# Second phase of a two-phase kernel: the order of the tasks within a step, made anew on four engines

## What was changed

The tasks and their instructions stay the same; the order of the tasks in the `step` functions of GpSimd, VectorE, ScalarE and TensorE of the second phase is another, and `tanh_gate` has one wait more (on the decay factors, `s_wdec`). SyncE's list stays.

```diff
--- before.py
+++ after.py
@@ -934,36 +934,37 @@
                 if pre:
                     mix(n, 0)
                     mix(n, 1)
+                    mix(n, 2)
                 if scan:
                     product(m, 0)
                     product(m, 1)
-                    product(m, 2)
-                    product(m, 4)
-                if post:
-                    gate_output(l, scan)
                 if more:
                     rstd1(p)
                 if scan:
+                    product(m, 2)
+                    product(m, 4)
+                if post:
+                    gate_output(l, scan)
+                if scan:
                     product(m, 5)
                     product(m, 6)
-                if pre:
-                    mix(n, 2)
+                    product(m, 8)
+                if pre:
                     mix(n, 3)
                 if scan:
-                    product(m, 8)
                     product(m, 9)
-                if post:
-                    rstd2(l)
+                if pre:
+                    mix(n, 4)
                 if scan:
                     product(m, 10)
-                if pre:
-                    mix(n, 4)
+                if more:
+                    xa_state(p)
+                if post:
+                    rstd2(l)
                 if scan:
                     product(m, 12)
                     product(m, 13)
                     product(m, 14)
-                if more:
-                    xa_state(p)
 
             run(pool, step)
 
@@ -1185,23 +1186,28 @@
                     prefixes(m)
                     for d in range(2, CH + 1):
                         decay_key(m, d)
-                    decay_rec(m)
+                if post:
+                    wkv_sum(l)
+                if scans:
                     near_products(m, 0)
                     near_products(m, 1)
+                    near_products(m, 2)
+                    near_products(m, 3)
+                    decay_rec(m)
                 if post and at_least(n, 3):
                     finish(later(n, -3))
-                if post:
-                    wkv_sum(l)
+                if pre:
+                    mix(n, 0)
+                if scans:
+                    bonus_value(m)
                 if more:
                     stats1(p)
                 if pre:
-                    mix(n, 0)
                     mix(n, 1)
+                    mix(n, 2)
                 if post:
                     centre(l)
                 if scans:
-                    bonus_value(m)
-                    near_products(m, 2)
                     scan(m)
                     near_values(m, 0)
                     product(m, 3)
@@ -1209,28 +1215,25 @@
                     group_norm(l)
                 if scans:
                     near_values(m, 1)
-                if pre:
-                    mix(n, 2)
-                if scans:
-                    near_products(m, 3)
-                if pre:
-                    mix(n, 3)
-                if scans:
-                    product(m, 7)
-                if post:
-                    residual(l)
-                if scans:
-                    product(m, 11)
-                if post:
-                    stats2(l)
                 if more:
                     apply1(p)
                 if pre:
+                    mix(n, 3)
                     mix(n, 4)
+                if scans:
+                    near_values(m, 2)
+                if post:
+                    residual(l)
+                    stats2(l)
+                if scans:
+                    product(m, 7)
+                if more:
+                    token_shift(p)
                 if post:
                     apply2(l)
                 if scans:
-                    near_values(m, 2)
+                    product(m, 11)
+                    near_values(m, 3)
                 if post:
                     shift2(l)
                 if scans:
@@ -1238,13 +1241,10 @@
                 if post:
                     ffn_input(l, xk2, "ffn_k", s_xk2)
                     ffn_input(l, xr2, "ffn_r", s_xr2)
-                if scans:
-                    near_values(m, 3)
+                if more:
+                    mix_input(p)
                 if pre:
                     gate(n)
-                if more:
-                    token_shift(p)
-                    mix_input(p)
                 if is_batch(l, B - 1):
                     finish(l)
 
@@ -1323,6 +1323,7 @@
 
             def tanh_gate(b):
                 act.wait_ge(s_gmm, count(b, 1, 1))
+                act.wait_ge(s_wdec, count(b, 1, 1))
                 if at_least(b, 1):
                     act.wait_ge(s_g, count(later(b, -1), 1, 1))
                 act.activation(tg[:].rearrange("p c t -> p (c t)"), pre_bank[USE_BANK["g"]][:, 0:CT], ACT.Tanh,
@@ -1429,38 +1430,36 @@
                 if is_batch(l, 0):
                     act.wait_ge(s_setup, 1)
                 if scans:
+                    chunk_keys(m)
+                if pre:
+                    tanh_maa(n)
+                if scans:
+                    chunk_keys_decayed(m)
+                    copy_keys(m)
+                    copy_state(m)
                     spread_decay(m)
-                    copy_state(m)
-                    chunk_keys(m)
-                    chunk_keys_decayed(m)
-                if pre:
-                    tanh_maa(n)
-                if scans:
-                    copy_keys(m)
-                if post:
-                    square(l)
-                if scans:
                     copy_sums(m, 0)
                     copy_sums(m, 1)
                 if pre:
                     tanh_td(n)
                 if post:
+                    square(l)
+                if pre:
+                    decay_rate(n)
+                if post:
                     gn_rstd(l)
+                    gn_affine(l)
                 if pre:
                     copy_value(n)
-                if post:
-                    gn_affine(l)
-                if pre:
-                    decay_rate(n)
-                    decay_factor(n)
                     copy_key(n)
-                if post:
-                    xc_affine(l)
                 if more:
                     xa_affine(p)
-                if pre:
+                if post:
+                    xc_affine(l)
+                if pre:
+                    copy_vtok(n)
                     copy_rec(n)
-                    copy_vtok(n)
+                    decay_factor(n)
                     tanh_gate(n)
                 if post:
                     relu_square(l)
@@ -1684,51 +1683,52 @@
                     maa_first(n)
                 if scans:
                     transpose_keys(m)
+                if pre:
+                    maa_second(n, (0, 1))
+                if scans:
+                    chunk_sums_free(m)
                     bonus(m)
-                if pre:
-                    maa_second(n, (0, 1))
-                if scans:
-                    chunk_sums_free(m)
+                    chunk_sums(m)
+                if pre:
+                    maa_second(n, (2,))
+                    decay_first(n)
                 if post:
                     gn_mean(l)
-                if scans:
-                    chunk_sums(m)
-                if pre:
-                    decay_first(n)
+                if pre:
+                    decay_second(n)
+                if scans:
+                    attend_near(m, 0)
+                    attend_near(m, 1)
                 if post:
                     gn_var(l, scans)
-                if scans:
-                    attend_near(m, 0)
                 if pre:
                     project(n, 1, "wv", s_vmm)
-                    decay_second(n)
-                if scans:
-                    attend_near(m, 1)
-                if pre:
-                    maa_second(n, (2,))
                 if scans:
                     attend_near(m, 2)
+                if pre:
+                    project(n, 2, "wk", s_kmm)
+                if scans:
                     reduce(m, 0)
                 if pre:
                     maa_second(n, (3, 4))
+                if scans:
+                    attend_near(m, 3)
                 if post:
                     project_out(l)
-                if scans:
-                    reduce(m, 1)
-                    attend_near(m, 3)
-                if pre:
-                    project(n, 2, "wk", s_kmm)
-                    project(n, 3, "wr", s_rmm)
-                if post:
-                    transpose_post(l)
-                if pre:
-                    transpose_value(n)
-                if scans:
-                    reduce(m, 2)
                 if more:
                     transpose_x(p)
                 if pre:
+                    project(n, 3, "wr", s_rmm)
+                if scans:
+                    reduce(m, 1)
+                if post:
+                    transpose_post(l)
+                if pre:
```

(89 more changed lines are left out.)

## The computation

```python
xa = _ln(x, ln1_w, ln1_b)
sx = jnp.concatenate([state[:, 1:2] - xa[:, :1], xa[:, :-1] - xa[:, 1:]], axis=1)
xxx = jnp.tanh((xa + sx * maa_x) @ maa_w1).reshape(b, l, 5, DM)
xxx = jnp.einsum('blfd,fde->blfe', xxx, maa_w2)
xm = xa[:, :, None] + sx[:, :, None] * (maa_stack + xxx)
xk, xw, xv, xr, xg = (xm[:, :, j] for j in range(5))
w = jnp.exp(-jnp.exp(time_decay + jnp.tanh(xw @ td_w1) @ td_w2)).reshape(b, l, h, s_)
r = (xr @ Wr.T).reshape(b, l, h, s_)      # k and v likewise
g = jax.nn.silu(xg @ Wg.T)
def step(s, rkvw):
    r_t, k_t, v_t, w_t = rkvw
    a = k_t[..., :, None] * v_t[..., None, :]
    out = jnp.einsum('bhi,bhij->bhj', r_t, u * a + s)
    s = a + w_t[..., :, None] * s
    return (s, out)
_, out = jax.lax.scan(step, s0, rkvw)
...
og = ((og - m) / jnp.sqrt(va + 1e-05)).reshape(b, l, e) * gn_w + gn_b
x1 = x + og * g @ Wo.T
xc = _ln(x1, ln2_w, ln2_b)                # then sx2, xk2, xr2 as above
rr = jax.nn.sigmoid(xr2 @ Wfr.T)
kk = jnp.square(jax.nn.relu(xk2 @ Wfk.T))
return x1 + rr * (kk @ Wfv.T)
```

## Where the time went without the edit

| | |
|---|---|
| time, median of 3 runs | 1564.92 us (1564.41 to 1566.0) |
| profiled execution | 1566.05 us, span 1564.0 us |
| TensorE busy | 1417.6 us, 91% of the span |
| VectorE busy | 924.6 us, 59% |
| ScalarE busy | 719.6 us, 46% |
| GpSimd busy | 469.6 us, 30% |
| mean granted TensorE clock | 0.957 |

### Its profile

One profiled execution on the slowest core, in us unless ns is written; L12 is line 12 of the kernel. 1 busy time (PEld: TensorE's weight loads), 2 busy tenths in 40 slices (PEclk: granted clock), 3 DMA queues, 4 the chain that ended last, 5 costly groups with the idle time before them and its releaser, 6 DMA issues. The chain is left out here.

```text
span 1564.0 us, 41370 instructions
## 1 busy us (share of the span) xinstructions
PE 1417.6 (91%) x16448; PEld 1015.8 (65%) x16448; DVE 924.6 (59%) x2287; ACT 719.6 (46%) x1772; POOL 469.6 (30%) x530
## 2 busy tenths in 40 slices
PE   4999999999999999568799999998998999999965
PEld 3777777777777777356475656564756575657522
DVE  2444444444444443337777887778777878887651
ACT  3666666666666666422443334333433443334312
POOL 1211111111111111124333543353335324533330
PEclk9999999999999999877999999999999999999977
DMA  7531111111111100020000001000000000000000
GB/s 202 148 87 39 39 39 37 37 37 37 37 37 37 37 13 13 18 116 12 19 26 19 9 24 26 25 3 24 25 19 8 25 26 19 8 25 20 19 7 12
DMA packets 25695, 55.12 MB, mean 35 GB/s; under 512 B 3984, under 2 KB 6672, under 8 KB 24016
## 3 DMA queue, kind: packets, MB, share of 16 engines
q1 hardware_dynamic: 25552, 52.99, 11.9%
HBM read 42.23 MB, written 7.34 MB: 32 GB/s over the span
## 5 line engine op out<-in xcount | busy, mean ns | idle before, releaser
L899 POOL TENSOR_TENSOR rst<-rp,st 128x448 f32<-128x448 f32 x192 | 194.6, 1037 | 73.5 <-DVE st L1095 73.5
L269 POOL TENSOR_TENSOR aT_lo<-whole,aT_hi 128x375 fp32r<-128x375 f32 x64 | 58.7, 917 | 445.1 <-ACT whole L421 442.3
L891 POOL TENSOR_TENSOR xm<-mixed,xa 128x448 f32<-128x448 f32 x80 | 85.3, 1081 | 299.4 <-DVE mixed L1024 262.0
L341 DVE CUSTOM_DVE_ANT_0 probs<-a_bank,unmask 112x375 f32<-112x375 f32 x256 | 126.0, 545 | 79.6 <-PE a_bank L538 72.4
L440 ACT ACTIVATE probs<-probs,least 112x375 f32<-112x375 f32 x256 | 153.8, 608 | 0.0
L347 DVE RECIPROCAL inv_rows<-sums 112x128 f32<-112x128 f32 x64 | 61.0, 953 | 155.8 <-ACT probs L440 155.8
L449 ACT COPY probsT<-a_bank 125x448 f32<-125x448 f32 x192 | 90.1, 536 | 51.7 <-PE a_bank L593 51.7
L1103 DVE TENSOR_TENSOR rst<-rp,st 128x448 f32<-128x448 f32 x64 | 111.7, 1747 | 0.0
L593 PEld LDWEIGHTS a_bank<-ident_sb,probs 112*125 112x125 f32 x768 | 90.8, 188 | 31.1 <-ACT keyT L431 16.3
L1599 PE MATMUL b_bank<-rst,b_collect 128*32 128x448 f32 x512 | 68.5, 606 | 37.5 <-DVE rst L1103 36.6
L593 PE MATMUL a_bank<-ident_sb,probs 112*125 112x112 f32 x768 | 99.3, 279 | 3.4 <-ACT probs L440 3.4
(11 more groups left out here) (167 smaller groups left out, 3139.2 us busy)
## 6 DMA issues: line engine op xcount, KB each, us to landing
ctx_tok<-in_ctx SPq DMA_DIRECT2D x16, 750.0 KB
xT_sb<-in_xT SPq DMA_DIRECT2D x16, 224.0 KB, 9.7
x_tok<-in_x SPq DMA_DIRECT2D x16, 224.0 KB, 9.4
x_between_layers<-x_sb SPq DMA_DIRECT2D x16, 224.0 KB, 2.3
b_x<-x_between_layers SPq DMA_DIRECT2D x16, 224.0 KB, 2.8
x_post<-x_between_layers SPq DMA_DIRECT2D x16, 224.0 KB, 2.8
out_dram<-fin SPq DMA_DIRECT2D x16, 224.0 KB, 2.3
vbd<-vtok SPq DMA_DIRECT2D x208, 16.0 KB
```

The source lines that it names most:

```text
L341: dve.tensor_tensor_reduce(out=probs[:, g % 2, i], in0=score_bank[i][0:T, 0:TC], in1=unmask[:, m[1]], scale=-SCALE, scalar=-LOWEST, op0=AL ...
L891: pool.tensor_tensor(xm[:, f % 2], mixed[:, f % 2], xa[:, :, 1:T + 1], ALU.add).then_inc(s_xm, 1)
L899: pool.tensor_tensor(by_chunk(rst[:, j % NPROD]), by_chunk(rp[:].rearrange("p c t -> p (c t)")), state_of(j), ALU.mult).then_inc(s_pprod, 1)
```

## On the chip

Change in run time: -4.1%.

| | before | after |
|---|---|---|
| time, median | 1565.46 us | 1499.51 us |
| ratio, 95% interval | | 0.9586 (0.9567 to 0.9604) |
| span of the profiled execution | 1564.0 us | 1502.5 us |
| TensorE, VectorE, GpSimd busy | 1417.6, 924.6, 469.6 us | 1399.5, 885.0, 487.1 us |

The kernel is 66 us faster by the medians, and 61.5 us between the two profiled executions. One execution of the old kernel with a single move on TensorE (the first experiment) took 7193.11 us and counts as slow: it is left out of that median.

What follows compares the result with a forecast made beforehand. TensorE was taken to set the second phase's pace. Of 31.3 + 8.7 + 24 = 64 us removable, three quarters (48 us) plus some 4 us at the ends gave 1565 - 52 = 1513 us, range 1490 to 1545.

Steps and rivals of the forecast that it cites:

- The removable time: Second phase, TensorE's path: 31.3 us idle for product 7, 8.7 before the last two mixing products, 24 slow clock; 64 us.
- The clock term: Granted clock 1.00 or 0.93, middle 0.965: some 1.7 us of every 48 us, about 24 us over 700 us.
- The count of three quarters: Of the 64 us that could go from TensorE's path in the second phase, three quarters, 48 us, were counted as gain.
- little slack at two places: Last two mixing products behind the value copy, second product group behind product 7; VectorE at about 39 of 48 us.
- The ends of the phase: Ends of the second phase: some 4 us of gain, added to the 48 us.
- What stands before the second group: TensorE, mid-step: the change puts the key projection and the output projection ahead of the second group of state products.
- That other ready work alone would do: TensorE, second phase: after the reordering it finds its inputs ready nearly everywhere, its own work unchanged; 48 us of gain.
- That the four lists are one change: Second phase: moves on TensorE, ScalarE and VectorE were forecast together at 1513 us, with no share per list.
- The other side: Product 7 stretched to 5 us, four product groups waiting over 2.6 us: 2 us more per step, 1593 us; slower 0.09.

Runs made afterwards that it cites:

- the first experiment: Kernel before, with TensorE's second group of state products and fourth attention group moved behind the key projection: 1592.94 us (three of four executions), ratio 1.0184.

## Afterwards

### Why the prediction held

The main cause of the 66 us: in the middle of each step TensorE stood idle for 2.6 us before the second group of state products, and in nine of twelve full steps it ran at a lower clock behind that pause; the new order gives it ready work there, and keeps VectorE and GpSimd from opening the same hole at another group. With that one group put back in its old place directly behind the output projection, the new kernel took 1566.4 us, against 1499.5 us with it behind the receptance projection and 1563.5 us for the old kernel beside it: the idle 2.6 us came back in each step, although the product that TensorE waited for took only 0.66 us (in the new order VectorE makes it behind the residual, which needs the output projection).

The lower clock, in windows of the kernel before that go from the end of the idle time to the end of the key projection (us, busy of PE, PEld, DVE, ACT, POOL, granted clock, DMA):

```profile
986.86:991.44 4.58, 4.58 (x74) 3.57 (x76) 4.50 (x13) 0.00 (x0) 1.90 (x3) 1.00 0.00 0
1036.85:1044.48 7.63, 7.63 (x74) 5.64 (x76) 5.64 (x16) 0.00 (x0) 1.87 (x3) 0.58 0.01 2
1036.85:1038.50 1.65, 1.65 (x8) 0.20 (x8) 1.61 (x4) 0.00 (x0) 0.00 (x0) 0.50 0.04 10
```

The same work takes 4.58 us in one step and 7.63 us in the next, behind the same 2.6 us of idle time; in the latter the granted clock begins at 0.50, the lower of its two levels (1.2 GHz). Three of the twelve steps are like the first, nine have 0.58 to 0.73 over the whole window.

- *The removable time*: the prediction named three terms, 31.3 us of idle time for VectorE's product 7, 8.7 us for the decay rate, and 24 us of slow clock. In twelve full steps they measured 34.3 (3.0 of it because the output projection itself takes 3.4 us from start to start and not 3.7), 8.8 and 18.6 us. Right in kind. The clock term was taken from the middle of two windows' clocks, for 700 us, where the twelve steps are 625 us, and it came out too large.
- *The count of three quarters*: this is the step that was mis-sized. The prediction kept 48 of 64 us, and expected little slack at two places, the last two mixing products and the second product group. In the shorter steps, of 46.4 us, neither has a wait, and TensorE is busy for 46.45 of 46.50 us at a clock of 1.00; the three terms went whole, 61.7 us in twelve steps. About 6 us came back around the bonus and the chunk sums in every other step. The ends of the phase gave 5.7 us where 4 were expected, all of it in the last steps.
- *What stands before the second group*: the prediction said the key and the output projection. The output projection stood there already, and the key projection went ahead of the first group as well; what now fills the time directly in front of the second group is the next batch's transposes and the receptance projection, 3.7 us together.
- *That other ready work alone would do*: the prediction's argument was mainly about TensorE, and by itself that argument is wrong. In the old kernel, moving only the second product group (and the fourth attention group with it) behind the key projection made it slower, 1592.9 against 1563.5 us. The earlier key projection let GpSimd run on without its 4 us of idle time; VectorE's last layer-norm instruction started within that run and took 4.66 us, and TensorE waited 2.8 us for it, with the slow clock behind. With one wait on GpSimd that keeps it off until this instruction is done, it took 0.54 us and the kernel 1525.0 us, 38 us under the old kernel beside it.
- *That the four lists are one change*: TensorE's new list with the three old ones took 1782.4 us, and the four new lists but for VectorE's 1678.4 us. In both, TensorE waits in the new order for what another engine still delivers in the old one.
- *The other side*: the way to a slower kernel was product 7, stretched to 5 us again behind the statistics, with the slow clock behind each wait. It did not come: product 7 takes 0.6 to 0.7 us there, since GpSimd's run of products ends about when it starts, in the step from 996.98 us only 0.08 us later. Nothing in the forecast worked that meeting out, so this part is luck. Product 3, in front of the first group, did go from 1.40 to 2.85 us, and TensorE did not wait for it. With product 7 put earlier on VectorE, in front of the fourth mixing product, the new kernel took 1509.0 us.

What stretched product 7 in the old kernel is the run of GpSimd's instructions that it fell into, in the timeline of the kernel before:

```profile
1030.46 1.89 POOL L899 TENSOR_TENSOR rst<-rp,st 128x448 f32<-128x448 f32 x2
...
1032.32 2.06 POOL L891 TENSOR_TENSOR xm<-mixed,xa 128x448 f32<-128x448 f32 x2
1034.34 1.89 POOL L899 TENSOR_TENSOR rst<-rp,st 128x448 f32<-128x448 f32 x2
```

And product 3 of the same step, in another run of GpSimd:

```profile
1022.02 4.49 POOL L899 TENSOR_TENSOR rst<-rp,st 128x448 f32<-128x448 f32 x4 [3.05 <-DVE st L1095]
...
1024.28 1.40 DVE L1103 TENSOR_TENSOR rst<-rp,st 128x448 f32<-128x448 f32 x1
```

In the first, six instructions without a gap end at 1036.23; product 7 started at 1031.64 and ended at 1036.71, 0.5 us later. The same instruction takes 0.62 us where GpSimd is idle. The Trainium skill (SBUF — State Buffer, "SBUF: two separate sides") says that VectorE and GpSimd share a pair of ports under an exclusive lock, which whichever starts first holds for a whole instruction. The trace agrees that one of them waits, and VectorE's product, with two inputs in SBUF, is of a kind that the page names. For product 3 a hold of one instruction fits: it took 1.40 us and ended at 1025.68, 0.8 us before the run of four did. For product 7 it does not: the measured hold goes through five instructions, to the end of the run, and that decides. What makes the difference between the two no run here shows.

Left open: a pause around the chunk sums in five of the twelve full steps, every other one, where TensorE is idle for 0.6 to 2.1 us in all. It waits there for no engine that the profile shows, the old kernel has it as well (3.1 against 1.9 us for the chunk sums in two neighbouring steps), and behind one of the five the granted clock was 0.50 (1242.0 to 1244.5 us). What the profile does show there are transfers of the kind `instruction`: four in the 11.5 us around the pause that begins at 1044.9 us in the new kernel (1040 to 1051.5), three in 15 us of the step before (992 to 1007). No run here tried whether they hold TensorE. Nor did any run take GpSimd's or ScalarE's new list alone, so the shares of these lists in the gain are not known.

### What to carry to other kernels

Before moving work into a hole of the busiest engine, follow what its earlier end sets free on the other engines: here a GpSimd that no longer had to wait ran into VectorE's next instruction, and the hole opened again further down TensorE's list. On a chain of engines that issue in order, the lists are one schedule, and a good order on one of them can cost 14% when the others keep theirs. A VectorE instruction of 0.6 us with 5 us in the profile was here one that waited for GpSimd's run to end, so look at the run it starts in, and give that run a gap or the instruction another place only where something waits for it.

### What was not expected of the hardware

The hold between VectorE and GpSimd goes both ways and can last for a run: VectorE's product took 5.07 us in a run of six GpSimd instructions (0.62 us alone), its layer-norm instruction 4.66 us in another (0.54 us where a wait kept GpSimd still), and where VectorE's run was the first, GpSimd's gate took 1.89 us (1.14 us in the kernel before). It does not always last so long: product 3 of the old kernel took 1.40 us and ended within a run of four. VectorE's mixing products, which read PSUM, kept their 1.05 us per four beside a running GpSimd.
